# Last tile's high part in two halves with its turns ahead of two deltas, last deltas part by part, and the flag of the rests made before the first statistics

## The edit

- ScalarE makes the last tile's high part as two halves of 1,024 columns, counted by a new semaphore; TensorE turns each half when it is there, VectorE subtracts each half likewise.
- On TensorE the last tile's `turn_hi` now stand ahead of parts 2 and 3 of tile 14's delta, and the first `turn_lo` ahead of the second `mid_hi`.
- The last tile's deltas are made part by part (high and low product of one part, then the next).
- VectorE makes the flag of the rests right behind the parameters, ahead of the first tile's statistics, and ScalarE scales the first tile of `x` behind one half row of the context, not behind two.

```diff
--- before.py
+++ after.py
@@ -191,6 +191,7 @@
         h_bias_ready, h2_ready, h_hi_ready, h_lo_ready = sem("h_bias_ready"), sem("h2_ready"), sem("h_hi_ready"), sem("h_lo_ready")
         hi_turned, hiT_ready = sem("hi_turned"), sem("hiT_ready")
         lo_turned, loT_ready = sem("lo_turned"), [sem("loT_ready0"), sem("loT_ready1")]
+        last_hi = sem("last_hi")
         hi_used, lo_used, mids_read, mids_scaled = sem("hi_used"), sem("lo_used"), sem("mids_read"), sem("mids_scaled")
         gate_step, top_ready, exp_done = sem("gate_step"), sem("top_ready"), sem("exp_done")
         gated_ready, gate_turned, gT_step, gT_ready = sem("gated_ready"), sem("gate_turned"), sem("gT_step"), sem("gT_ready")
@@ -490,8 +491,8 @@
                 nc.scalar.activation(expd[:, :], mids[:, ER:J], ACT.Exp, bias=neg_top[:, :], scale=1.0).then_inc(exp_done, 1)
 
             scale_row(0)
+            scale_x(0)
             scale_row(1)
-            scale_x(0)
             scale_row(2)
             scale_row(3)
             scale_row(4)
@@ -616,7 +617,13 @@
                 if b < LAST:
                     copy_q1T(b + 1)
                 gate_exp(b - 1)
-            high_part(LAST)
+
+            act.wait_ge(h_bias_ready, TILES)
+            act.wait_ge(hi_turned, 2 * LAST)
+            act.wait_ge(h_lo_ready, 4 * LAST)
+            for h in range(2):
+                nc.scalar.activation(h_hi[:, half(h)], xr[:, LAST % RING, half(h)], ACT.Identity,
+                                     bias=h_bias[:, LAST % 2:LAST % 2 + 1], scale=h_rstd[:, LAST % 2:LAST % 2 + 1]).then_inc(last_hi, 1)
             copy_hiT(LAST, 0)
             copy_hiT(LAST, 1)
             copy_loT(LAST)
@@ -684,7 +691,10 @@
                     product(b, n, k, general)
 
             def turn_hi(b, h):
-                pe.wait_ge(h_hi_ready, b + 1)
+                if b == LAST:
+                    pe.wait_ge(last_hi, h + 1)
+                else:
+                    pe.wait_ge(h_hi_ready, b + 1)
                 if b == 0:
                     pe.wait_ge(x1_ready, parts_done(0, 2 + h))
                 wait(pe, loT_ready[h], b)
@@ -745,13 +755,9 @@
                 pe.wait_ge(x1_ready, NB * TILES)
                 pe.wait_ge(out_ready, NB * LAST)
                 banks = ps_delta + ps_main
-                for n in range(2):
+                for n in range(NB):
                     pe.matmul(banks[n][:, :], gT_hi[:, :], lora_bT[:, cols(n)], start=True, stop=False)
-                pe.wait_ge(gT_ready, TILES)
-                for n in range(2):
-                    pe.matmul(banks[n][:, :], gT_lo[:, :], lora_bT[:, cols(n)], start=False, stop=True).then_inc(delta_done, 1)
-                for n in range(2, NB):
-                    pe.matmul(banks[n][:, :], gT_hi[:, :], lora_bT[:, cols(n)], start=True, stop=False)
+                    pe.wait_ge(gT_ready, TILES)
                     pe.matmul(banks[n][:, :], gT_lo[:, :], lora_bT[:, cols(n)], start=False, stop=True).then_inc(delta_done, 1)
 
             def scales_of_a():
@@ -1059,13 +1065,15 @@
                     main(b, 3, general, 0, 14)
                     turn_gate(b - 1, min(b + 2, TILES))
                     main(b, 3, general, 14)
-                for n in range(NB):
-                    delta(LAST - 1, n)
+                delta(LAST - 1, 0)
+                delta(LAST - 1, 1)
                 turn_hi(LAST, 0)
                 turn_hi(LAST, 1)
+                delta(LAST - 1, 2)
                 mid_hi(LAST, 0)
+                turn_lo(LAST, 0)
+                delta(LAST - 1, 3)
                 mid_hi(LAST, 1)
-                turn_lo(LAST, 0)
                 turn_lo(LAST, 1)
                 mid_lo(LAST, 0)
                 mid_lo(LAST, 1)
@@ -1252,10 +1260,10 @@
                 nc.vector.tensor_tensor(x1, src[:, :], x1, ALU.add).then_inc(out_ready, 1)
 
             parameters()
+            rests_of_points()
             stats_x(0, 0)
             stats_x(0, 1)
             var_x(0)
-            rests_of_points()
             scale_of_x(0)
             stats_x(1, 0)
             code_row(0)
@@ -1541,13 +1549,13 @@
 
             dve.wait_ge(h_bias_ready, TILES)
             dve.wait_ge(h_lo_ready, 4 * LAST)
+            dve.wait_ge(lo_turned, 2 * LAST)
             for h in range(2):
                 nc.vector.tensor_scalar(work[h], xr[:, LAST % RING, half(h)], h_rstd[:, LAST % 2:LAST % 2 + 1],
                                         h_bias[:, LAST % 2:LAST % 2 + 1], ALU.mult, ALU.add).then_inc(h2_ready, 1)
-            dve.wait_ge(h2_ready, 2 * TILES)
-            dve.wait_ge(lo_turned, 2 * LAST)
-            dve.wait_ge(h_hi_ready, TILES)
             for h in range(2):
+                dve.wait_ge(h2_ready, 2 * LAST + h + 1)
+                dve.wait_ge(last_hi, h + 1)
                 nc.vector.tensor_tensor(h_lo[:, half(h)], work[h], h_hi[:, half(h)], ALU.subtract).then_inc(h_lo_ready, 2)
             for n in range(1, NB):
                 add_delta(LAST - 1, n)
```

## The program it belongs to

```python
def fake_quant(x, scale, zp):                      # s, z scalars
    q = clip(round(x / s + z), 0, 255)
    return (q - z) * s
x = x + tanh(g_xattn) * matmul(fake_quant(layernorm(x)), fake_quant(ctx))
h = layernorm(x)                                    # second normalisation
logits = h @ Wr.T                                   # 4 experts, top 2 kept, softmax over them
mid    = einsum('tf,erf->ter', h, A)                # rank 16 for each expert
delta  = sum_e gates[:, e] * einsum('ter,eor->teo', mid, B) * 4
x = x + tanh(g_ffn) * delta
```

## Where the time went without the edit

| | before |
| --- | --- |
| median of 3 runs | 384.49 us (383.94 to 385.21) |
| profiled execution | 386.0 us, span 384.3 us |
| TensorE (PE) busy | 331.1 us, 86% |
| VectorE (DVE) busy | 290.6 us, 76% |
| ScalarE (ACT) busy | 251.1 us, 65% |
| GpSimd (POOL) busy | 95.9 us, 25% |

### Profiler output for the unedited kernel

How to read it: one execution, slowest core, us unless ns; L and a number is a source line. 1 busy time by engine, 2 the same in 40 slices (tenths; PEclk the granted TensorE clock), 3 DMA queues, 4 the chain that set the end, 5 groups by cost and what they waited for, 6 DMA issues and landing times. The chain is left out here.

```text
span 384.3 us, 6347 instructions
## 1 busy us (share of the span) xinstructions
PE 331.1 (86%) x2325; PEld 187.1 (49%) x2325; DVE 290.6 (76%) x715; ACT 251.1 (65%) x206; POOL 95.9 (25%) x107
## 2 busy tenths in 40 slices
PE   0148989999996689999989999999999999999374
PEld 0013434445654555555556556565556565646152
DVE  3677698679997899989756786869595969674834
ACT  1756948959999899499798065655556474743230
POOL 3100140003554341051045050504141322323000
PEclk9998999999999699999999999999999999999865
DMA  7999999950036779873641432232323201111022
GB/s 223 417 417 419 422 417 422 417 190 0 3 108 235 283 269 348 257 256 93 184 161 57 165 127 93 113 107 110 111 107 113 95 18 66 45 56 56 0 109 110
DMA packets 19185, 69.17 MB, mean 180 GB/s; under 512 B 2256, under 2 KB 2256, under 8 KB 19024
## 3 DMA queue, kind: packets, MB, share of 16 engines
q1 hardware_dynamic: 19152, 68.73, 47.9%
HBM read 51.94 MB, written 16.78 MB: 179 GB/s over the span
## 5 line engine op out<-in xcount | busy, mean ns | idle before, releaser
L658 PE MATMUL ps_main<-q,q1T 128*128 128x512 f16 x832 | 197.5, 379 | 2.1 <-ACT q1T L459 1.5
L658 PEld LDWEIGHTS ps_main<-q,q1T 128*128 128x128 f16 x832 | 77.3, 98 | 87.2 <-issue 9.0
L445 ACT ACTIVATE c_code<-q,small_tile 128x1024 uint8<-128x1024 f32 x62 | 74.7, 1239 | 24.6 <-DVE q L1118 12.7
L469 ACT ACTIVATE h_parts<-xr,small_tile 128x2048 f16<-128x2048 f32 x16 | 33.5, 2094 | 45.1 <-DVE small_tile L1196 45.1
L389 POOL TENSOR_TENSOR h_parts<-work,h_parts 128x512 f16<-128x512 f32 x30 | 34.9, 1185 | 65.9 <-ACT work L475 65.9
L1118 DVE TENSOR_SCALAR q<-c_code,small_tile 128x1024 f16<-128x1024 f16 x64 | 36.1, 566 | 15.9 <-ACT c_code L445 15.6
L1179 DVE SCALAR_TENSOR_TENSOR xr<-ps_main,small_tile,xr 128x512 f32<-128x512 f32 x52 | 38.7, 745 | 8.3 <-PE ps_main L658 8.1
L1252 DVE TENSOR_TENSOR xr<-ps_delta,xr 128x512 f32<-128x512 f32 x62 | 41.2, 681 | 4.9 <-PE ps_delta L740 3.3
L1123 DVE BATCH_NORM_STATS2 small_tile<-xr 128x6 f32<-128x512 f32 x64 | 40.9, 682 | 5.0 <-DMA xr<-in_x 5.0
L1184 DVE BATCH_NORM_STATS2 small_tile<-xr 128x6 f32<-128x512 f32 x64 | 43.6, 688 | 0.9
L481 ACT COPY hT<-ps_turn 128x1024 f16<-128x1024 f16 x32 | 31.4, 1007 | 17.9 <-PE ps_turn L692 17.8
(11 more groups left out here) (119 smaller groups left out, 393.4 us busy)
## 6 DMA issues: line engine op xcount, KB each, us to landing
q<-in_ctx SPq DMA_DIRECT2D x62, 512.0 KB, 8.7
xr<-in_x SPq DMA_DIRECT2D x32, 512.0 KB, 5.2
out_x<-xr SPq DMA_DIRECT2D x30, 512.0 KB, 2.8
h_parts<-in_B SPq DMA_DIRECT2D x1, 1024.0 KB, 16.4
q1T<-in_ctx SPq DMA_DIRECT2D x2, 512.0 KB, 8.4
out_x<-xr SPq DMA_DIRECT2D x4, 256.0 KB, 2.3
xr<-in_A SPq DMA_DIRECT2D x1, 544.0 KB, 17.0
small_tile<-in_params SPq DMA_DIRECT2D x1, 3.0 KB, 2.6
```

Source lines behind the costliest of these rows:

```text
L445: nc.scalar.activation(c_byte[:, i % 2, :], stage(i), ACT.Identity, bias=par[:, 3:4], scale=inv_s[:, 1:2]).then_inc(row_scaled, 1)
L469: nc.scalar.activation(h_hi[:, :], xr[:, b % RING, :], ACT.Identity, bias=h_bias[:, b % 2:b % 2 + 1], scale=h_rstd[:, b % 2:b % 2 + 1]).th ...
L658: mm = pe.matmul(product_bank(b, n)[:, :], q1T_of(b)[:, k, :], q2[:, batch(b), k, cols(n)], start=(k == 0), stop=(k == KT - 1))
```

## Measured

Faster: a run takes 1.8% less time than it did.

| | before | after |
| --- | --- | --- |
| median | 384.46 us (383.94 to 385.21, 4 runs) | 377.75 us (377.15 to 378.06, 4 runs) |
| profiled execution | 386.0 us, span 384.3 us | 377.55 us, span 375.8 us |
| ratio | | 0.9822, 95% interval 0.9801 to 0.9843 |

The change takes 6.7 us off. The two profiled executions lie 8.5 us apart, more than the medians do: the one of before was 1.5 us above its median and 0.8 us above the slowest of its four timed runs.

A forecast was written before the change was run, and what follows sets the result against it. The prediction took the kernel to be held at its head by the late flag and at its tail by one chain through all engines: 384.5 - 3.8 (tail) - 1.7 (head) = 379.0 us, range 375.8 to 381.8.

The forecast's parts named there:

- the head's term: Start of the kernel: an earlier flag lets TensorE start earlier; 1.7 us counted as kept, between 0 and 2.7.
- Tail, the block: Last tile: turns wait behind parts 2 and 3 of tile 14's delta; with halves the first starts near 361.6 us.
- Tail, the size: Last tile: reduction of 373.64 us comes near 369.9; 3.8 us gained, at least 3, 4.6 if the clock stays higher.
- The sum: Whole kernel: 384.5 us less 3.8 at the tail and 1.7 at the head gives 379.0 us.
- Last deltas part by part: Kernel's end: first addition starts about 0.4 us earlier, but the end waits for TensorE's eighth product, so no gain.
- Head, the cost behind the flag: Start: 6.5 us read as register load, branch and code; flag near 5.6 us makes TensorE ready by about 12.1.
- Head, what is kept: Start: VectorE's first copy 2.7 us earlier; TensorE waits for context rows more often until 82 us, so 1.7 us kept.
- The scaling of x ahead of a context half row: Start: counted within the scaled tile's time, near 13.2 us, where the first quantised tile was at 14.26.
- The feared loss in the stall near 120 to 130 us: Mid-kernel: reordered head makes this stall grow at a lowered clock, eating both gains, about 385.5 us; slower given 0.02.

## Looking back

### Why the prediction was right, and where its terms were off

The prediction was 379.0 us, between 375.8 and 381.8, and faster; 377.75 us was measured, 6.7 us less than before. The direction holds, and so do the two places where the time lay, but the head's term was too small by half, and the reason given for keeping it small was wrong.

**The main cause.** The 6.7 us have two causes of about the same size, at the two ends. At the head, TensorE's whole program stood behind a branch on a flag that VectorE made late; with nothing changed but the flag's instructions moved ahead of the first statistics, the time went from 384.69 to 381.34 us. At the tail, TensorE's queue had the last tile's turns behind a delta product that waited for VectorE; with the whole change at the tail and none at the head the time went from 384.99 to 381.05 us, and with nothing changed but TensorE's order there from 384.99 to 381.81.

**Tail, the block.** The prediction said that the turns, started 6.3 us after the high part, wait only because part 3 of tile 14's delta stands ahead of them and needs an addition behind both subtractions. Right: with the order alone changed the turns started 2.15 us after the start of the high part. Making the high part in halves alone gave 0.9 us in the median (ratio 0.9979, interval 0.9956 to 1.0001, so no gain isn't excluded), and in its trace the turns came 0.8 us earlier.

**Tail, the size.** Predicted 3.8 us up to VectorE's reduction of the last mid products, which opens the last gates, with 4.6 if the clock stays higher; the two traces show 4.4, the other kernels with an unchanged tail put it between 3.6 and 4.4, and the tail timed alone gave 3.9. The sum took TensorE's slow rate for the whole stage. The rows of busy time by stretch (us; busy us of PE, PEld, DVE, ACT, POOL; granted clock; DMA; GB/s), before and then after:

```profile
361.00:366.00 5.00, 0.20 (x2) 0.20 (x2) 4.31 (x6) 1.59 (x1) 0.00 (x0) 0.54 0.00 0
...
369.00:373.00 4.00, 3.34 (x34) 3.07 (x35) 0.69 (x1) 1.87 (x2) 0.00 (x0) 0.67 0.22 88
```

```profile
361.00:363.00 2.00, 2.00 (x18) 1.90 (x18) 0.98 (x2) 0.42 (x2) 0.00 (x0) 0.59 0.45 184
363.00:366.00 3.00, 2.06 (x34) 1.54 (x33) 1.72 (x4) 0.98 (x1) 0.00 (x0) 1.00 0.47 193
366.00:369.00 3.00, 0.43 (x2) 0.24 (x2) 2.30 (x13) 0.30 (x1) 0.00 (x0) 1.00 0.09 34
369.00:374.00 5.00, 3.39 (x8) 2.06 (x8) 2.93 (x5) 0.00 (x0) 0.00 (x0) 0.66 0.42 160
```

Before, TensorE did two matmuls in the 5 us from 361, and from 362 us the granted clock was 0.50, which is 1.2 GHz. It stayed there while the turns, the first mid products and most of the low turns ran, and was back at 1.00, 2.4 GHz, only from 372 us. After, the clock fell too, behind the 3.2 us wait for the high part: 0.61 from 359 to 360 us and 0.50 from 360 to 362. But the turns began 1.3 us behind the start of the high part and not 6.3, and from 363 us the clock was 1.00, so the second half of the stage ran at the full rate. In the last stretch, behind 3 us with two instructions, it fell again, to 0.66, and the last deltas ran at the lower rate in both kernels for most of their time. The second eight mid products took 0.65 us, the first eight 1.13.

**Last deltas part by part.** Predicted: the first addition starts earlier, the end does not come earlier. In the two kernels with this order the first addition started 4.24 and 4.52 us behind the reduction, in the six without it 4.28 to 5.11; and it was 7.49 and 7.68 us from the reduction to the end, in the six without it 6.82 to 7.93. No gain shows; a small one isn't excluded, as no kernel was timed with this part alone.

**Head, the cost behind the flag.** The prediction read the 6.5 us from the flag (11.34 us) to TensorE's first turn (17.90) as register load, branch and code. That the cost stands there is shown: with wait, load, branch and the second copy of the program taken out, the flag still late, the first turn started at 14.06, behind the scaled tile, and the kernel took 380.75 us against 384.69. The Trainium skill's page "Runtime: NRT & Kernel Launch", section "Instruction fetch mechanics", says that a taken branch to code that isn't at hand stops the engine until that code is fetched; the traces fit this without proving it, with 6.5 us to the first turn and a second stop of 2.05 us (weights loaded at 21.35, products from 23.40) in the kernel before. How the 6.5 us divide among load, branch and fetch, and whether the second stop is a fetch, no run here shows.

**Head, what is kept: the step that missed.** The prediction took the first copy 2.7 us earlier (2.54 measured), and then said that a TensorE running ahead waits for context rows more often, so that 1.7 us are kept. Both halves of that were off. It left out the second stop: without it the first products start 4.6 us earlier. And it gave back too much: 1.3 us went up to the copy of tile 1, and next to nothing after that. ScalarE's copy of tile 4 came at 83.54 instead of 86.78 us, 3.2 us earlier (2.4 to 3.2 against the traces of all five kernels with a late flag), and the flag's move alone was worth 3.4 us in time (interval 2.3 to 4.2). TensorE did not wait for rows more often. From 28 to 82 us it waited for them twice before and twice after, as long each time and 3.24 us earlier (before, then after):

```profile
49.04 0.61 PE L658 MATMUL ps_turn<-q,q1T 128*128 128x512 f16 x2 [1.15 <-DVE q L1118]
...
53.87 0.60 PE L658 MATMUL ps_turn<-q,q1T 128*128 128x512 f16 x2 [0.77 <-DVE q L1118]
```

```profile
45.80 0.60 PE L665 MATMUL ps_turn<-q,q1T 128*128 128x512 f16 x2 [1.15 <-DVE q L1126]
...
50.63 0.61 PE L665 MATMUL ps_turn<-q,q1T 128*128 128x512 f16 x2 [0.77 <-DVE q L1126]
```

The load stream did run at its full rate until 82 us, but as far as the traces show these rows came late from the engines and not from memory: in the same stretch ScalarE, which scales them, waited 7.5 us for VectorE in either kernel, and none of its listed waits is for a transfer. TensorE was busy 9.85 and 10.00 of 10 us in the stretches from 60 to 80 us before the change. So I read that the engines' own work set the pace there, and such work started earlier ends earlier. The busy rows and the waits were in the trace of before; the prediction argued from the DMA line instead.

**The scaling of x ahead of a context half row** was counted in the head's time of the scaled tile. Alone it gave nothing (ratio 1.0000, 0.9985 to 1.0015), since the scale itself came late from VectorE; with the flag early, the first copy moved by 0.06 us.

**The sum.** Timed apart, the flag gave 3.4 us and the tail 3.9, together 7.3; the change gave 6.7, within what the intervals allow. The ratios multiply to 0.9818 and the change measured 0.9822. The feared loss in the stall near 120 to 130 us did not come: of the lead of 3.24 us at 86.78 the copy of tile 5 (136.17 before, 133.12 after) still had 3.05, although the clock granted from 120 to 130 us was lower than before, 0.51 against 0.80.

### What to carry to other kernels

An engine whose whole program hangs on a run-time flag waits for the flag and then for what stands behind it, 6.5 us here, before its first instruction; make the flag from the first data that arrive, ahead of all else on the engine that makes it. When an engine waits in a tail, read what stands in its queue behind the waiting instruction: here one delta product held 16 turns that were ready 4 us earlier, and swapping the order gave 3.2 of the 3.9 us of the whole rewrite of the tail, with intervals that overlap. Whether an earlier start is kept through a load phase was told here by what the consumer waits for and how busy it is, and not by the DMA rate.

### What the runs showed of the hardware

With a late flag there were two stops: TensorE's first turn started 6.5 to 6.7 us behind the flag, at 17.86 to 17.91 us in all five kernels with a late flag and a branch, and a second stop between the first weight load and its products ended at 23.13 to 23.40 us in the same five. With the flag 5.6 us earlier, or without the branch, both were gone. TensorE's granted clock fell to 0.50 in the tail of both kernels: before, between 361 and 362 us, when TensorE had waited 1.7 us and worked 0.7; after, between 359 and 361 us, when it had waited 3.2 us and made the first eight turns. It was back at 1.00 from 372 us before and from 363 us after. Work that no edit touches, 272 us in the middle, took between 271.25 and 274.14 us from one profiled execution to the next.
